# Preparing the next stage's first batch inside the last batch of each stage

### What is the reference?

```python
x = L0_attn_x
h = _layernorm(x, axis=-1) * (1 + ca) + sa
x = x + ga * _L0_attn_ref(h, ...)          # stage 1: window attention
h = _layernorm(x, axis=-1) * (1 + cb) + sb
x = x + gb * _L0_ffn_ref(h, ...)           # stage 2: latent attention, stage 3: 8 experts
# inside _L0_ffn_ref: u = h + _attention(_rmsnorm(h, w_ln1)); u + _moe(_rmsnorm(u, w_ln2))
h = _layernorm(x, axis=-1) * (1 + ca) + sa
x = x + ga * _L1_attn_ref(h, ...)          # stage 4: rope attention
h = _layernorm(x, axis=-1) * (1 + cb) + sb
x = x + gb * _L1_ffn_ref(h, ...)           # stage 5: 16 experts
```

### Which lines change?

- The tiles that hold the first batch (rows, store, statistics) and ten semaphores are allocated once for all stages, in `Ahead`. In its last batches each stage loads the next stage's first batch, which it stored itself earlier, and its DVE and POOL measure and normalise it. Ahead of the latent attention this also holds the modulation and the second normalisation.
- The stages' heads start with the transposes of that batch; the code that treated batch 0 at the head is gone. Loads, weight products and splits at the heads are reordered, with separate semaphores for groups of loads; `m0` and `m1` transpose the first batch into four banks in place of one.
- Semaphores are cleared by ranges of consecutive numbers, one instruction each.

```diff
+def ranges(used):
+    out = []
+    for num in sorted(sem.num for sem in used):
+        if out and out[-1].stop == num:
+            out[-1] = range(out[-1].start, num + 1)
+        else:
+            out.append(range(num, num + 1))
+    return out
 def cleared_after(nc, used):
...
-            for sem in used:
-                sp.sem_clear(sem)
+            for nums in ranges(used):
+                sp.sem_clear(nums)
+class Ahead:
...
+    def load(self, sp, src):
+        sp.dma_start(self.rows[:, :, :], src).then_inc(self.loaded, 16)
+    def stats_of(self, v, t):
+        if t == 0:
+            v.wait_ge(self.loaded, 16 * (self.stage + 1))
+        v.bn_stats(self.st[:, t, :], self.rows[:, t, :]).then_inc(self.stats, 1)
...
+    def normalize(self, v, t):
+        if t == 0:
+            v.wait_ge(self.rstd_ready, self.stage + 1)
+        v.tensor_scalar(self.rows[:, t, :], self.rows[:, t, :], self.mv[:, t, 0:1], self.rstd[:, t:t + 1],
+                        ALU.subtract, ALU.mult).then_inc(self.normed, 1)
...
# window attention, SyncE: after the store of batch 1
+                if b == 1:
+                    sp.wait_ge(xstore, 64 * 2)
+                    sp.wait_ge(filled, plan.index["turn", B - 1, 3] + 1)
+                    nxt.load(sp, X[:, 0:TT, :])
+                    nxt.load_rows(sp, ROWS[2, 0, :], ROWS[3, 0, :])
# window attention, DVE: slots s of 64, w = s % 16
+                if b + 2 == B and 8 <= w < 12:
+                    for t in range(2 * (w - 8), 2 * (w - 8) + 2):
+                        nxt.stats_of(v, t)
+                    if w == 11:
+                        nxt.aggregate(v)
+                if 44 <= s < 48:
+                    for t in range(2 * (s - 44), 2 * (s - 44) + 2):
+                        nxt.normalize(v, t)
+                if 48 <= s < 56:
+                    nxt.stats_again(v, s - 48)
+                if s == 56:
+                    nxt.aggregate2(v)
+                if 57 <= s < 61:
+                    for t in range(2 * (s - 57), 2 * (s - 57) + 2):
+                        nxt.divide_again(v, t)
# window attention, POOL
+                if 47 <= s < 55:
+                    nxt.modulate(g, s - 47)
+                if s == 56:
+                    nxt.root_again(g)
# latent attention, SyncE: the head's loads
-            load(0)
-            sp.dma_start(wqT, W["l_wqT"]).then_inc(wload, 16)
-            sp.dma_start(kvbT, W["l_kvbT"]).then_inc(wload, 16)
-            sp.dma_start(won, W["l_won"]).then_inc(wload, 16)
-            sp.dma_start(pairs, W["l_pairs"]).then_inc(wload, 16)
+            sp.dma_start(w_ln[:, :], W["l_ln1"]).then_inc(lnload, 16)
+            sp.dma_start(wqT, W["l_wqT"]).then_inc(qload, 16)
+            sp.dma_start(kvbT, W["l_kvbT"]).then_inc(qload, 16)
             for k in range(KC):
-                sp.dma_start(wp[:, k, :, 1, :], W["l_wrope"][k]).then_inc(wload, 16)
-            sp.dma_start(wkva[:, :, :], W["l_wkva"]).then_inc(wload, 16)
+                sp.dma_start(wp[:, k, :, 1, :], W["l_wrope"][k]).then_inc(pload, 16)
+            sp.dma_start(wkva[:, :, :], W["l_wkva"]).then_inc(pload, 16)
...
+            sp.dma_start(won, W["l_won"]).then_inc(oload, 16)
+            sp.dma_start(pairs, W["l_pairs"]).then_inc(oload, 16)
# latent attention, DVE and SyncE: the last batch
+                if m == 16 * (B - 1) + 2:
...
+                    nxt.load(sp, Ud[:, 0:TT, :])
...
+                if m == 52 and i >= 1:
+                    nxt.stats_of(v, i - 1)
+                if (m, i) == (53, 0):
+                    nxt.aggregate(v)
+                if m == 54 and i >= 1:
+                    nxt.divide(v, i - 1)
# experts, TensorE: the head
-            pe.wait_ge(wload, 5 * 16)
             for u in range(4):
                 turn(0, u)
+            pe.wait_ge(wload, 4 * 16)
             router(0, 0)
```

More of the change, by code:

```diff
@@ L85, in enter_context, with __init__, local, load_rows @@
         return self.used[-1]
+class Ahead:
+    ROOTS = (0, 1, 4, 5)
+    def __init__(self, sb, signal):
+        self.stage = 0
+        self.rows, self.store = sb("rows", [P, TT, C]), sb("store", [P, 3, TT, C])
+        self.scale, self.bias = sb("scale", [P, C]), sb("bias", [P, C])
+        self.st, self.mv = sb("st", [P, TT, 6]), sb("mv", [P, TT, 2])
+        self.std, self.rstd, self.minus_half = sb("std", [P, TT]), sb("rstd", [P, TT]), sb("minus_half", [P, TT])
+        self.loaded, self.stats, self.rooted, self.rstd_ready, self.normed = (
+            signal(n) for n in ("loaded", "stats", "rooted", "rstd", "normed"))
+        self.rowed, self.scaled, self.shifted, self.stat2, self.root2 = (
+            signal(n) for n in ("rowed", "scaled", "shifted", "stat2", "root2"))
+    def local(self):
+        return self.st, self.mv, self.std, self.rstd, self.minus_half
+    def load(self, sp, src):
+        sp.dma_start(self.rows[:, :, :], src).then_inc(self.loaded, 16)
+    def load_rows(self, sp, scale, bias):
+        sp.dma_start(self.scale[:, :], scale.partition_broadcast(P)).then_inc(self.rowed, 16)
+        sp.dma_start(self.bias[:, :], bias.partition_broadcast(P)).then_inc(self.rowed, 16)
+    def stats_of(self, v, t):
+        if t == 0:
+            v.wait_ge(self.loaded, 16 * (self.stage + 1))
+        v.bn_stats(self.st[:, t, :], self.rows[:, t, :]).then_inc(self.stats, 1)
+    def aggregate(self, v):
+        v.wait_ge(self.stats, 2 * TT * self.stage + TT)
+        for t in range(TT):
+            v.bn_aggr(self.mv[:, t, :], self.st[:, t, :]).then_inc(self.stats, 1)
+    def root(self, g):
+        done = self.ROOTS[self.stage]
+        g.wait_ge(self.stats, 2 * TT * (self.stage + 1))
+        g.tensor_scalar(self.std[:, :], self.mv[:, :, 1], EPS, None, ALU.add).then_inc(self.rooted, 1)
+        g.wait_ge(self.rooted, done + 1)
+        g.tensor_tensor(self.rstd[:, :], self.std[:, :], self.minus_half[:, :], ALU.pow).then_inc(self.rstd_ready, 1)
+    def square_root(self, g):
+        done = self.ROOTS[self.stage]
+        g.wait_ge(self.stats, 2 * TT * (self.stage + 1))
+        g.tensor_tensor(self.std[:, :], self.mv[:, :, 0], self.mv[:, :, 0], ALU.mult).then_inc(self.rooted, 1)
+        g.wait_ge(self.rooted, done + 1)
+        g.tensor_tensor(self.std[:, :], self.std[:, :], self.mv[:, :, 1], ALU.add).then_inc(self.rooted, 1)
+        g.wait_ge(self.rooted, done + 2)
+        g.tensor_scalar(self.std[:, :], self.std[:, :], EPS, None, ALU.add).then_inc(self.rooted, 1)
+        g.wait_ge(self.rooted, done + 3)
+        g.tensor_tensor(self.rstd[:, :], self.std[:, :], self.minus_half[:, :], ALU.pow).then_inc(self.rstd_ready, 1)
+    def normalize(self, v, t):
[3 more added lines that the diff above has]
+                        ALU.subtract, ALU.mult).then_inc(self.normed, 1)
+    def divide(self, v, t):
+        if t == 0:
+            v.wait_ge(self.rstd_ready, self.stage + 1)
+        v.tensor_scalar(self.rows[:, t, :], self.rows[:, t, :], self.rstd[:, t:t + 1], None, ALU.mult)\
+            .then_inc(self.normed, 1)
+    def modulate(self, g, t):
+        if t == 0:
+            g.wait_ge(self.rowed, 32)
+        out = self.store[:, 1, t, :]
+        g.wait_ge(self.normed, t + 1)
+        g.tensor_tensor(out, self.rows[:, t, :], self.scale[:, :], ALU.mult).then_inc(self.scaled, 1)
+        g.wait_ge(self.scaled, t + 1)
+        g.tensor_tensor(out, out, self.bias[:, :], ALU.add).then_inc(self.shifted, 1)
+    def stats_again(self, v, t):
+        v.wait_ge(self.shifted, t + 1)
+        v.bn_stats(self.st[:, t, :], self.store[:, 1, t, :]).then_inc(self.stat2, 1)
+    def aggregate2(self, v):
+        v.wait_ge(self.stat2, TT)
+        for t in range(TT):
+            v.bn_aggr(self.mv[:, t, :], self.st[:, t, :]).then_inc(self.stat2, 1)
+        v.wait_ge(self.stat2, 2 * TT)
+        v.tensor_tensor(self.st[:, :, 0], self.mv[:, :, 0], self.mv[:, :, 0], ALU.mult).then_inc(self.stat2, 1)
+        v.wait_ge(self.stat2, 2 * TT + 1)
+        v.tensor_tensor(self.mv[:, :, 1], self.mv[:, :, 1], self.st[:, :, 0], ALU.add).then_inc(self.stat2, 1)
+    def root_again(self, g):
+        g.wait_ge(self.stat2, 2 * TT + 2)
+        g.tensor_scalar(self.std[:, :], self.mv[:, :, 1], EPS, None, ALU.add).then_inc(self.root2, 1)
+        g.wait_ge(self.root2, 1)
+        g.wait_ge(self.normed, TT)
+        g.tensor_tensor(self.rstd[:, :], self.std[:, :], self.minus_half[:, :], ALU.pow).then_inc(self.root2, 1)
+    def divide_again(self, v, t):
+        if t == 0:
+            v.wait_ge(self.root2, 2)
+        v.tensor_scalar(self.rows[:, t, :], self.store[:, 1, t, :], self.rstd[:, t:t + 1], None, ALU.mult)\
+            .then_inc(self.normed, 1)
@@ L149, in windowed_attention @@
         bo = sb("bo", [P, C])
-        pen, penb = sb("pen", [P, 2, P]), sb("penb", [P, 2, P], BF16)
-        hot, hotb = sb("hot", [P, 2, P]), sb("hotb", [P, 2, P], BF16)
+        penb, hotb = sb("penb", [P, 2, P], BF16), sb("hotb", [P, 2, P], BF16)
         ones = sb("ones", [P, 32])
```

(181 more changed lines are left out.)

136 lines of the change are left out of this document (64 added, 72 removed).

### What does the profiler show before the change?

The page is one execution under the profiler, slowest core; times in us unless marked ns, Lnnn a source line. Parts: engine busy times, 40 slices in busy tenths (PEclk is TensorE's granted clock), DMA queues, the critical chain, the costliest instruction groups (busy, mean ns, idle before and its releaser), DMA issues. The chain is left out here.

```text
span 2802.4 us, 44877 instructions
## 1 busy us (share of the span) xinstructions
PE 2468.3 (88%) x16732; PEld 2002.5 (71%) x16732; DVE 1795.1 (64%) x3102; ACT 1312.8 (47%) x1967; POOL 841.8 (30%) x982
## 2 busy tenths in 40 slices
PE   7999747999999999999999669999478876999998
PEld 5777635677777777777777458888467765888887
DVE  6888845776768676867677256555455536666564
ACT  5666523665655665666666333332134323333322
POOL 1233233443435343534333112021246631000000
PEclk9999968999999999999999879999779886999999
DMA  4110123433343334333333030000200012000000
GB/s 132 28 37 27 32 74 108 120 93 90 110 125 96 100 105 131 100 101 98 120 101 100 33 138 20 36 33 16 98 8 33 18 57 78 9 25 22 19 8 16
DMA packets 126297, 188.78 MB, mean 67 GB/s; under 512 B 34280, under 2 KB 89856, under 8 KB 122816
## 3 DMA queue, kind: packets, MB, share of 16 engines
q1 hardware_dynamic: 124288, 185.37, 21.4%
q10 hardware_dynamic: 1792, 0.53, 0.1%
HBM read 116.34 MB, written 55.34 MB: 61 GB/s over the span
## 5 line engine op out<-in xcount | busy, mean ns | idle before, releaser
L1095 DVE TENSOR_REDUCE l_negmax<-l_mx 128x1 f32<-128x512 f32 (+3 forms) x608 | 394.2, 655 | 137.9 <-PE l_mx L1457 137.2
L1334 ACT ACTIVATE l_Phi<-l_s 128x1024 fp32r<-128x1024 f32 x288 | 295.3, 1025 | 266.0 <-PE l_s L1477 258.5
L1107 DVE TENSOR_TENSOR l_Plo<-l_s,l_Phi 128x1024 fp32r<-128x1024 f32 x288 | 350.1, 1216 | 13.8 <-ACT l_s L1338 13.5
L2526 ACT ACTIVATE m_hidhi<-m_h 128x512 fp32r<-128x512 f32 x168 | 106.4, 633 | 457.8 <-DVE m_h L2384 457.8
L1488 PE MATMUL l_o<-l_Phi,l_V 128*128 128x256 f32 x1152 | 309.6, 290 | 7.3 <-ACT l_Osb L1346 3.0
L1475 PE MATMUL l_s<-l_QA,l_KK 128*128 128x512 f32 x576 | 284.8, 494 | 27.9 <-DVE l_Plo L1107 24.0
L1488 PE MATMUL l_o<-l_Plo,l_V 128*128 128x256 f32 x1152 | 302.8, 284 | 0.0
L1338 ACT ACTIVATE l_s<-l_s 128x1024 f32<-128x1024 f32 x288 | 294.9, 1024 | 0.0
L1457 PE MATMUL l_mx<-l_KK,l_QA 128*128 128x512 f32 (+3 forms) x768 | 273.2, 395 | 21.0 <-DVE l_negmax L1095 9.7
L1488 PEld LDWEIGHTS l_o<-l_Phi,l_V 128*128 128x128 f32 x1152 | 222.1, 193 | 42.8 <-issue 31.3
L1477 PE MATMUL l_s<-l_QB,l_KL 65*128 65x512 f32 x576 | 231.2, 401 | 0.0
(11 more groups left out here) (430 smaller groups left out, 6236.1 us busy)
## 6 DMA issues: line engine op xcount, KB each, us to landing
l_qd<-l_qs SPq DMA_DIRECT2D x256, 128.0 KB, 2.4
l_QA<-l_qd SPq DMA_DIRECT2D x64, 512.0 KB, 3.7
l_QB<-l_qd SPq DMA_DIRECT2D x64, 256.0 KB, 4.3
l_R<-l_rd SPq DMA_DIRECT2D x128, 128.0 KB, 2.9
l_rps<-l_rp SPq DMA_DIRECT2D x128, 64.0 KB, 1.9
m_xb<-xs SPq DMA_DIRECT2D x8, 1024.0 KB, 4.9
w_xb<-in_x SPq DMA_DIRECT2D x4, 1024.0 KB, 10.8
w_Vodd<-w_V SPq DMA_DIRECT2D x8, 512.0 KB, 6.3
```

The source lines that it names most:

```text
L1095: v.tensor_reduce(negmax[:, n % 2, at + h0:at + h1], piece_of(number, chunk), AX.X, ALU.max, negate=True).then_inc(reduced, 1)
L1107: v.tensor_tensor(Plo[:, s % 3].rearrange("p u h q -> p (u h q)"), S2[s % 2][:, :], Phi[:, s % 3].rearrange("p u h q -> p (u h q)").bitcas ...
L1334: a.activation(Phi[:, s % 3].rearrange("p u h q -> p (u h q)"), S2[s % 2][:, :], ACT.Exp, scale=L_D ** -0.5).then_inc(exped, 1)
L2526: a.activation(hidhi[:, n % 3, :], h[:, n % 2, :], ACT.Copy).then_inc(high, 1)
```

### How fast was the old version?

| | before |
|---|---|
| median of 3 runs | 2794.32 us (2794.04 to 2800.37) |
| profiled execution | 2804.2 us, span 2802.4 us |
| PE busy | 2468.3 us (88%) |
| DVE busy | 1795.1 us (64%) |
| ACT busy | 1312.8 us (47%) |
| POOL busy | 841.8 us (30%) |
| mean granted TensorE clock | 0.94 |

### What was predicted before the run?

The kernel was taken as TensorE-bound inside its stages (88% busy) but idle at four stage boundaries. Terms 72 + 3 - 7 = 68 us gave 2726 us, between 2706 and 2750; faster by over 0.3% had chance 0.95.

### What happened to the run time?

The kernel now needs 2.4% less time.

| | before | after |
|---|---|---|
| median | 2795.01 us (2794.04 to 2800.37) | 2728.24 us (2726.86 to 2730.77) |
| ratio to before | | 0.9755, 95% interval 0.9742 to 0.9769 |
| profiled execution | 2804.2 us | 2728.7 us |
| PE busy | 2468.3 us (88%) | 2466.3 us (90%) |
| DVE busy | 1795.1 us | 1795.0 us |

The kernel became 66.8 us faster, with the same busy time on TensorE and VectorE: only idle time went. The two traces differ by 75.5 us, since the profiled execution of before was 9 us above its median; sums over the traces therefore exceed the timed gain.

A forecast was written before the change was run, and what follows sets the result against it.

The forecast's parts named there:

- the transposes can start as soon as the semaphores are cleared: Heads of the four next stages: first batch already normalised in the chip; boundaries give about 25, 17, 14, 16, together 72 us.
- What then ends last is the landing of the next stage's weights and their splitting: Stage boundaries: the next stage's own weights landing and being split end last, so not all of the idle time goes.
- Clearing by ranges saves about 3 us each time: Boundaries: the first's 6.1 us from store to load shortens by about 3, an estimate, counted inside the 72 us.
- behind the last stage, where another 3 us were forecast: End of the kernel: the clears behind the last stage give another 3 us, added to the boundaries' 72.
- DVE and POOL have room for the added work, which costs 7 us over the four stages: Last batches: DVE busy 71.70 and POOL 23.76 of the window stage's last 95 us; 7 us of loss taken.
- The way to the other side: SyncE's and POOL's queues: new work ahead stretches last batches 20 us each, 80 against 75, giving 2800 us; slower 0.02.

### Why was the prediction right?

The main cause of the measured 66.8 us: the chain that readies a stage's first batch stood alone on the path at four boundaries, and now runs in the last batches beside other work. With measuring, normalising and modulating put back to the stages' heads, and all else as changed, the kernel took 2763.43 us against 2728.24: 35.2 us. In its trace the four boundaries were 45.0 us longer, 26.7 of them at the first, and the window stage gave 8.5 us back. With the load put back as well it took 2780.77 (17.3 more), with the semaphores cleared singly as well 2789.41 (8.6 more), and 6.0 us are left to the reordered heads and tiles. Each kernel is compared with the next, so that the four steps must add up to the gain; the last two are the least certain. The kernel with single clears alone put back was 14.1 us slower than the changed one, and the interval of the 6.0 us is 1.4 to 10.6.

Point by point:

- *At the boundaries TensorE waits for the first batch's chain, and the transposes can start as soon as the semaphores are cleared.* Right. They start at the barrier in all four new stages. The trace of the kernel after gives 28.9, 16.7, 14.4 and 17.7 us of gain from the last store to the stage's first score, gate or projection product, for a forecast of 25, 17, 14 and 16; 77.7 against 72. The profiled execution of the kernel before was 9 us above its median, so that part of this surplus may be its spread.
- *What then ends last is the landing of the next stage's weights and their splitting.* Right: 6.69 and 6.33 us behind the transposes of the expert stages end with a load, 3.92 us in the rope stage with a weight's split. In the expert stages these waits are new, and they are part of why idle times of 22.2 and 21.7 us gave only 16.7 and 17.7. The other part is that 5.20 and 5.00 us of idle time remain ahead of the transposes. In the rope stage a wait of 3.46 us stood behind the transposes before as well; there 24.9 us gave only 14.4 because 10.00 us remain ahead of them. The Trainium skill, in "DMA: Bandwidth & Descriptors", section "Rules for kernel authors", advises to issue a transfer early, compute, and wait on its semaphore late. The trace agrees: the load issued ahead in the window stage did not lengthen it (146.2 against 146.3 us), and putting it back to the heads cost 17.3 us.
- *Clearing by ranges saves about 3 us each time.* Right at the boundaries: the gap from store to load fell by 3.24, 3.17, 2.63 and 2.37 us, and with single clears alone put back it grew by 3.20, 3.46, 2.69 and 2.33 us. Too large behind the last stage, where another 3 us were forecast: the end became 2.1 us shorter, but single clears alone gave back only 0.52 of it, and what shortened the rest isn't shown. The kernel with single clears took 14.1 us more, of which the gaps and the end show 12.2.
- *DVE and POOL have room for the added work, which costs 7 us over the four stages.* The size was nearly right, its place and the room were not: the window stage alone took more. From the last store of batch 1 to its last store it grew from 146.6 to 154.8 us, 8.1 us. It was 154.8 again in the kernel with single clears, and 146.2, 146.3 and 147.0 in the three kernels with the preparation taken out of it. DVE was 75% busy at its end before, and I read the other 25% as room; but each slot's steps hang on DVE one after another (a maximum of 1.2 us, a subtraction of 1.2, a reciprocal of 0.95), so that part of the new DVE work put between them, about 14 us by the trace's mean durations, lengthens the slots. POOL's modulation did not hold the slots up: POOL stood idle until DVE's reciprocal ahead of all 18 of its last hand-offs to TensorE in that stage, and DVE never waited for the modulated tiles. DVE's own steps were hardly longer than before (the maximum 1.21 us after 1.18). No run took DVE's part alone out. About half of the 8.1 us is idle time of TensorE, 4.0 us, and half is busy time, 4.2 us more for the same 2002 matmuls at a mean granted clock of 0.92 in place of 0.95. That the clock fell because of the new pauses is argued, not shown. The latent, `m0` and rope stages took the work in without a loss that shows. Behind their heads they took 1160.2, 345.1 and 280.3 us, against 1163.8, 346.4 and 279.0 with everything but the reordered heads put back.
- *Not in the sum:* the other 2.2 us that the window stage was longer arose before its batch 1 was stored (230.43 us before, 232.67 after). They come and go between executions: the kernel with single clears, which has the same window stage as the changed one, stored that batch at 230.30. And `m1` gave back 4.0 of its 17.7 us behind its head (461.75 us before, 465.74 after). This comes with the reordered head and not with the early preparation: with clears, load and preparation all put back it was 465.6 too. There the first gate product came 4.8 us earlier behind the last store than in the kernel before, but the transposes of the routing's result only 2.9 us. In the changed kernel they stand 51.1 us behind the last store after 65.8, which is 14.7 us.
- *The way to the other side, that the queued load or POOL's modulation stretches the last batches by 20 us each,* did not happen. The load cost nothing where it was queued (146.2 us with it, 146.3 without), POOL's modulation held nothing up, and the one stage that stretched did so by 8 us, through DVE.

In all, the mechanism was right, and part of the closeness is luck: 68 us were forecast and 66.8 measured, while the terms missed in both directions. The boundaries gave 5.7 us more than forecast in the traces, the end 0.9 less, the window stage lost 8.1 where 7 were allowed for all four, and the reordering, 6.0 us with an interval of 1.4 to 10.6, had no term of its own.

### What carries over to other kernels?

Where a kernel runs in stages, look at the idle time of the bound engine just behind each barrier and follow it back: a chain of short steps on other engines, which inside the stage is hidden by the previous batch, stands bare for the first batch. It can be done in the last batch of the stage before if its input was stored early. Price what remains by the next wait in line (here the weights' landing and the barrier with its store), and price the host stage's added work by the engine that its loop passes through in series, not by that engine's free share.

### What did the runs show of the hardware?

- Clearing semaphores one instruction at a time at five places cost 14.1 us in a kernel of 2.7 ms, 2.3 to 3.5 us at each of the four boundaries and 0.5 us at the end. With range clears 2.87, 4.67, 3.42 and 2.82 us passed from the last store's issue to the next stage's first load. Most of that is the landing of the store, whose median is 2.0 us for 256 KB, 3.9 for 1 MB, 2.6 for 512 KB and 2.0 for 256 KB in these four places. That leaves 0.8 to 0.9 us for barriers and clears, against 3.2 to 4.2 us with single clears.
- TensorE's granted clock was 0.50, its level of 1.2 GHz, in the stretches around the boundaries in which it had been idle (380 to 400 us and 1611 to 1625 us before), and from the last store to the first score product of the latent stage its mean was 0.64 before and 0.75 after. The Trainium skill, in "TensorE: Matmul & The Clock Gate", section "What's actually happening", names 1.2 GHz as the level of an idle array, and the trace agrees. TensorE's busy time in that stretch did not fall against the kernel before (23.5 and 24.0 us), where the order of the work was another. With the preparation alone put back to the head and the same order it was 25.6 us at a mean clock of 0.61, against 24.0 us at 0.75 in the changed kernel: 1.6 us that the shorter wait gave beyond itself.
